# Second expert layer in quarters of the array, weight and bias setup on other engines, and a new order of the work

## What was changed

The second expert layer is made by four 64x64 products for each two of experts (rows and columns of the array in halves) in place of two 128x128 ones; for the second sequence the two experts come out in exchanged halves of the partitions, so `gb`, `w3` and `b2` have a second, exchanged copy (loaded with five more small transfers), and one semaphore tells of both banks. VectorE's six gating operations of a step stay, with their size. The bias rows of the third product are laid by GpSimd and finished by ScalarE and GpSimd. SyncE loads x as soon as the transposes that now come first of a pair's two have been done, and writes the gates out and brings them back in one step. The stages and the order of all engines' instructions in a step are drawn up anew (most of the diff; one example of a moved piece is shown), and four semaphores between VectorE's own operations are gone.

```diff
-        w3 = sb("w3", [128, J, C])
-        b3_in = sb("b3_in", [E, C])
+        w3 = sb("w3", [128, 2, J, C])
...
-            (w3[:, :, :], w["w3"]),
+            (w3[:, 0, :, :], w["w3"]), (w3[0:C, 1, :, :], w["w3"][C:2 * C]),
+            (w3[C:2 * C, 1, :, :], w["w3"][0:C]), (b2[:, 0, :], w["cols"][:, B2:B2 + J]),
+            (b2[0:C, 1, :], w["cols"][C:2 * C, B2:B2 + J]),
+            (b2[C:2 * C, 1, :], w["cols"][0:C, B2:B2 + J]),
         ]
+        weight_loads.append((b3[0:E, :], w["b3"][0:E]))
...
-                        sp.wait_ge(X_TURNED1.sem, X_TURNED1.at(p0 - 2))
+                        sp.wait_ge(X_TURNED0.sem, X_TURNED0.at(p0 - 2))
...
+                if on4:
+                    sp.wait_ge(GATES_COPIED.sem, GATES_COPIED.at(p4))
+                    sp.dma_start(spread[slot].rearrange("b e t -> (b e) t"), gateT[G:ROWS, slot, :]).then_inc(gates_out[slot], 16)
...
-                        of = half
+                        of = 1 - half
...
-                if on3:
-                    sp.wait_ge(GATES_COPIED.sem, GATES_COPIED.at(p3))
-                    sp.dma_start(spread[1 - slot].rearrange("b e t -> (b e) t"), gateT[G:ROWS, 1 - slot, :]).then_inc(gates_out[1 - slot], 16)
...
+                    pool.wait_ge(s_w, 16 * len(weight_loads))
+                    for part in range(3):
+                        pool.tensor_copy(b3_of[0:E, part * ROWS + G:part * ROWS + ROWS].rearrange("p (b e j) -> p b e j", b=2, e=E),
+                                         ident[0:E, 0:E].unsqueeze(1).unsqueeze(3).to_broadcast([E, 2, E, NT]))
+                    for e in range(E):
+                        half = slice(C * (e % 2), C * (e % 2) + C)
+                        i = pool.tensor_copy(
+                            b2_of[half, e // 2, 0:3 * ROWS].rearrange("p (c r) -> p c r", c=3)[:, :, G:ROWS].rearrange(
+                                "p c (b e j) -> p c b e j", b=2, e=E)[:, :, :, e, :],
+                            b2[:, 0, :][half, e // 2:e // 2 + 1].unsqueeze(2).unsqueeze(3).to_broadcast([C, 3, 2, NT]))
+                    i.then_inc(LAID.sem, 1)
...
-                    nc.tensor.matmul(bh[1][:, 0:T], w2[:, 0, :], e1[:, slot, 0, 1 * NT:2 * NT, :],
-                                     start=True, stop=True).then_inc(EXPERT2_PRODUCT_01.sem, 1)
...
+                        pe.wait_ge(EXPERT1_RELU_10.sem, EXPERT1_RELU_10.at(p4))
+                    pe.sem_inc(carrier)
+                    for b, odd in ((0, 0), (0, 1), (1, 1), (1, 0)):
+                        rows, at_ = slice(C * odd, C * odd + C), slice(C * (odd ^ b), C * (odd ^ b) + C)
+                        i = nc.tensor.matmul(bh[b][at_, 0:T], w2[rows, 0, C * odd:C * odd + C],
+                                             e1[rows, slot, 0, b * NT:(b + 1) * NT, :], start=True, stop=True)
+                    i.then_inc(EXPERT2_PRODUCT_0.sem, 1)
...
+                    pe.wait_ge(LAID.sem, LAID.at(0))
+                    nc.tensor.matmul(bk[0][:, 0:C], b3_of[:, :], b3[:, :], start=True, stop=False)
+                    for j in range(J):
+                        i = nc.tensor.matmul(bk[0][:, 0:C], b2_of[:, j, :], w3[:, 0, j, :], start=False, stop=j == J - 1)
+                    i.then_inc(B3.sem, 1)
...
+                            nc.tensor.matmul(bt[b * C:(b + 1) * C, 0:T], w3[:, b, j, :], e2g[:, 1 - slot, j, b * NT:(b + 1) * NT, :],
+                                             start=j == 0, stop=False, skip_group_check=True)
...
+                    act.wait_ge(OWN.sem, OWN.at("owned", 0))
+                    act.wait_ge(B3.sem, B3.at("mixed", 0))
+                    for j in range(NT):
+                        for b in range(2):
+                            i = nc.scalar.activation(b3_mix[:, j, b, :], bk[0][:, 0:C], ACT.Copy,
+                                                     scale=own_row[:, 2 * j + b:2 * j + b + 1])
+                    i.then_inc(B3.sem, 1)
+                    act.wait_ge(B3.sem, B3.at("spread", 0))
+                    nc.scalar.activation(b3_high[:, :, :, :], b3_mix[:, :, :, :], ACT.Copy).then_inc(B3.sem, 1)
+                    act.wait_ge(B3.sem, B3.at("high", 0))
+                    nc.scalar.activation(b3_minus[:, :, :, :], b3_high[:, :, :, :], ACT.Copy, scale=low_part[:, :]).then_inc(B3.sem, 1)
...
+                    dve.wait_ge(EXPERT2_PRODUCT_0.sem, EXPERT2_PRODUCT_0.at(p4))
+                    dve.wait_ge(gates_in[slot][0], moved(p4, slot, 2))
+                    V.scalar_tensor_tensor(out=e2g[:, slot, 0, 0 * NT:1 * NT, :].rearrange("p n t -> p (n t)"),
+                                           in0=bh[0][:, 0:T], scalar=b2_neg[:, 0, 0:1],
+                                           in1=gb[:, slot, 0, 0, :, :].rearrange("p n t -> p (n t)"),
+                                           op0=ALU.max, op1=ALU.mult)
...
+                    dve.wait_ge(gates_in[slot][1], moved(p4, slot, 2))
+                    V.scalar_tensor_tensor(out=e2g[:, slot, 0, 1 * NT:2 * NT, :].rearrange("p n t -> p (n t)"),
+                                           in0=bh[1][:, 0:T], scalar=b2_neg[:, 1, 0:1],
+                                           in1=gb[:, slot, 0, 1, :, :].rearrange("p n t -> p (n t)"),
+                                           op0=ALU.max, op1=ALU.mult).then_inc(GATED_01.sem, 1)
...
-                    V.tensor_reduce(low_part[:, :], ident[:, 2 * ROWS:3 * ROWS], AX, ALU.add, negate=True)
-                    V.tensor_reduce(row_of[:, :], ident[:, 0:3 * ROWS].rearrange("p (c r) -> p r c", c=3), AX, ALU.add
-                                    ).then_inc(B3.sem, 1)
-                    dve.wait_ge(B3.sem, B3.at("rows", 0))
-                    V.tensor_copy(b3[0:E, :], b3_in[:, :])
-                    V.tensor_scalar(b2_neg[:, :], b2[:, :], -1.0, None, ALU.mult)
-                    for part in range(3):
-                        here = slice(part * ROWS + G, part * ROWS + ROWS)
-                        for e in range(E):
-                            half = slice(C * (e % 2), C * (e % 2) + C)
-                            V.tensor_copy(b2_of[half, e // 2, here].rearrange("p (b e j) -> p b e j", b=2, e=E)[:, :, e, :],
-                                          b2[half, e // 2:e // 2 + 1].unsqueeze(2).to_broadcast([C, 2, NT]))
-                        V.tensor_copy(b3_of[0:E, here].rearrange("p (b e j) -> p b e j", b=2, e=E),
-                                      ident[0:E, 0:E].unsqueeze(1).unsqueeze(3).to_broadcast([E, 2, E, NT]))
-                    V.tensor_reduce(own_gate[:, :].rearrange("p (j b) -> p j b", b=2),
-                                    row_of[:, G:ROWS].rearrange("p (b e j) -> p j b e", b=2, e=E), AX, ALU.add
-                                    ).then_inc(B3.sem, 1)
-                    dve.wait_ge(B3.sem, B3.at("parts", 0))
-                    V.tensor_tensor(own_row[:, :].rearrange("p (j b) -> p j b", b=2),
-                                    own_gate[:, :].rearrange("p (j b) -> p j b", b=2),
-                                    row_of[:, 0:G].rearrange("p (b j) -> p j b", b=2), ALU.add).then_inc(B3.sem, 1)
-                if on1:
-                    dve.wait_ge(Q_NORM.sem, Q_NORM.at(p1))
-                    V.tensor_scalar(at[:, 0, :], bs[0:TP, AT0:AT0 + G], Q_LEAST, None, ALU.max).then_inc(Q_CLAMPED.sem, 1)
...
-                    V.tensor_tensor(b3_mix[:, :, :, :].rearrange("p j b c -> p (j b) c"), bk[0][:, 0:C].unsqueeze(1).to_broadcast([128, G, C]),
-                                    own_row[:, :].unsqueeze(2).to_broadcast([128, G, C]), ALU.mult).then_inc(B3.sem, 1)
-                    dve.wait_ge(B3.sem, B3.at("spread", 0))
-                    V.tensor_copy(b3_high[:, :, :, :], b3_mix[:, :, :, :]).then_inc(B3.sem, 1)
-                    dve.wait_ge(B3.sem, B3.at("high", 0))
-                    V.scalar_tensor_tensor(out=b3_parts[:, :, :, :].rearrange("p j b c -> p (j b c)"),
-                                           in0=b3_high[:, :, :, :].rearrange("p j b c -> p (j b c)"), scalar=low_part[:, :],
-                                           in1=b3_mix[:, :, :, :].rearrange("p j b c -> p (j b c)"), op0=ALU.mult, op1=ALU.add
-                                           ).then_inc(B3.sem, 1)
```

More of the change, by code:

```diff
@@ L184, in audio_tower @@
         SET = Chain(sem("setup"), "vw vwc bq bqc mean scaled centred bias low_bias high low")
[L185 removed]
+        B3 = Chain(sem("third_bias"), "mixed spread high minus parted")
+        OWN = Chain(sem("own_rows"), "rows chosen owned")
+        LAID = Done(sem("third_bias_laid"))
         WR2 = Done(sem("wr2_laid"))
@@ L375, in _ @@
             load(0, 0)
-            for dst, src in weight_loads:
+            for dst, src in weight_loads[:-1]:
                 sp.dma_start(dst, src).then_inc(s_w, 16)
             load(1, 1)
+            sp.wait_ge(s_fill, FILLS - 2)
+            for dst, src in weight_loads[-1:]:
+                sp.dma_start(dst, src).then_inc(s_w, 16)
             def step(s, slot, at_work):
@@ L478, in step @@
```

(114 more changed lines are left out.)

884 lines of the change are left out of this document (386 added, 498 removed).

## The computation

```python
h = depthwise_conv(x, w, stride=2) + b            # 5 taps, per channel
h = prelu(batch_norm_per_sequence(h))             # mean and var over (time, channels)
a = layernorm(h)
q, k, v = split(a @ W_qkv + b_qkv); q, k = centred(q), centred(k)
k2 = l2norm_over_tokens(k*k / sum(k*k)); q2 = l2norm(q*q / sum(q*q))
h = h + (v + q2 @ (k2.T @ v) / sqrt(N)) @ W_out + b_out
f = layernorm(h)
logits = softmax(relu(f @ router_w1 + b) @ router_w2 + b)      # 6 experts
w, i = top_k(logits, 2); w = softmax(w)
e = relu(f @ expert_w1 + b1); e = relu(e @ expert_w2 + b2); e = e @ expert_w3 + b3
out = h + sum over the two chosen experts of w * e
```

## Where the time went without the edit

| what | value |
|---|---|
| median of 3 runs (lowest, highest) | 349.24 us (348.65, 350.32) |
| the profiled execution: its own time | 347.89 us |
| the profiled execution: span | 346.1 us |
| PE, PEld (weight loads) busy | 302.2 us (87%), 206.1 us (60%) |
| DVE (VectorE) busy | 278.2 us (80%) |
| ACT (ScalarE) busy | 231.6 us (67%) |
| POOL (GpSimd) busy | 173.9 us (50%) |
| mean granted TensorE clock | 0.975 |
| chain that ended last, by engine | PE 75%, DVE 10%, ACT 5%, DMA 3% |

### Profiler output for the unedited kernel

The page is one execution under the profiler, slowest core; times in us unless marked ns, Lnnn a source line. Parts: engine busy times, 40 slices in busy tenths (PEclk is TensorE's granted clock), DMA queues, the critical chain, the costliest instruction groups (busy, mean ns, idle before and its releaser), DMA issues.

```text
span 346.1 us, 6652 instructions
## 1 busy us (share of the span) xinstructions
PE 302.2 (87%) x2096; PEld 206.1 (60%) x2096; DVE 278.2 (80%) x989; ACT 231.6 (67%) x536; POOL 173.9 (50%) x181
## 2 busy tenths in 40 slices
PE   1316667869999999999999999999999999998883
PEld 1215555747585858585858585858585857564341
DVE  6696638678989898989898989898989898765731
ACT  3234364579797979797979797979797978564320
POOL 0022364457575756565656565656565656553000
PEclk9999986689999999999999999999999999999999
DMA  4311000025352626272617261726162633425250
GB/s 109 81 39 34 17 2 0 2 66 116 73 131 64 143 68 137 48 157 61 141 42 160 58 144 44 158 51 151 44 158 46 156 87 71 100 59 131 70 116 22
DMA packets 43897, 29.02 MB, mean 84 GB/s; under 512 B 26888, under 2 KB 43880, under 8 KB 43880
## 3 DMA queue, kind: packets, MB, share of 16 engines
q1 hardware_dynamic: 43736, 28.80, 36.5%
q10 hardware_dynamic: 144, 0.01, 0.0%
HBM read 25.44 MB, written 3.36 MB: 83 GB/s over the span
## 4 chain that ended last, share of the span: by engine, by line
PE 75%; DVE 10%; ACT 5%; DMA 3%; issue 2%; POOL 2%; SPq 1%; DVEq 0%; ACTq 0%; POOLq 0%
PE bt L580 9%; PE bx L684 4%; PE bs L678 4%; PE bh L531 3%; PE bs L691 3%; PE bh L490 3%; PE bt L717 3%; PE bs L651 3%; PE bh L517 3%; PE bh L498 3%; PE bs L634 3%; PE bh L512 2%; PE bh L706 2%; DMA gb<-spread_gates 2%; PE bx L505 2%
## 5 line engine op out<-in xcount | busy, mean ns | idle before, releaser
L453 POOL TENSOR_TENSOR bn<-bn,minus_half 128x1 f32<-128x1 f32 x16 | 9.0, 561 | 55.0 <-DVE bn L1024 55.0
L580 PE MATMUL bt<-e2g,w 128*64 128x375 f32 x192 | 33.8, 486 | 1.2 <-DVE e2g L952 1.1
L449 POOL TENSOR_TENSOR hl<-t,hl 125x384 f16<-125x384 f32 x16 | 19.5, 1220 | 27.6 <-ACT hl L780 27.6
L427 POOL TENSOR_TENSOR at<-at,minus_half 125x6 f32<-125x6 f32 x16 | 21.3, 1333 | 19.5 <-DVE at L1124 19.5
L430 POOL TENSOR_TENSOR ln<-ln,minus_half 125x6 f32<-125x6 f32 x16 | 21.3, 1331 | 12.3 <-DVE ln L1156 12.3
L446 POOL TENSOR_TENSOR ln<-ln,minus_half 125x6 f32<-125x6 f32 x16 | 21.3, 1329 | 8.5 <-DVE ln L938 8.4
L580 PEld LDWEIGHTS bt<-e2g,w 128*64 128x64 f32 x192 | 12.3, 135 | 17.7 <-issue 15.1
L433 POOL TENSOR_TENSOR h<-hvb,att 125x384 f32<-125x384 f32 x16 | 18.7, 1166 | 7.9 <-DVE att L1189 7.9
L798 ACT ACTIVATE e_out<-bt 128x375 f32<-128x375 f32 x16 | 7.7, 484 | 21.9 <-PE bt L583 21.9
L822 ACT ACTIVATE yn<-y,bn 128x375 f32<-128x375 f32 x16 | 14.5, 903 | 11.6 <-DVE bn L1043 11.5
L742 ACT ACTIVATE xT<-bx 128x375 f32<-128x375 f32 x16 | 13.6, 851 | 10.4 <-PE bx L483 9.5
(11 more groups left out here) (256 smaller groups left out, 1095.5 us busy)
## 6 DMA issues: line engine op xcount, KB each, us to landing
gb<-spread_gates SPq DMA_DIRECT2D x64, 281.2 KB, 5.6
x_in<-x_dram SPq DMA_DIRECT2D x64, 93.8 KB
out_dram<-y_out SPq DMA_DIRECT2D x32, 93.8 KB
spread_gates<-gateT SPq DMA_DIRECT2D x16, 17.6 KB
const_in<-squares_const SPq DMA_DIRECT2D x1, 192.0 KB, 2.4
stack<-stack_dram SPq DMA_DIRECT2D x1, 192.0 KB
w<-w_dram SPq DMA_DIRECT2D x1, 192.0 KB
stack<-stack_dram SPq DMA_DIRECT2D x1, 96.0 KB
```

What stands on the lines that cost most here:

```text
L427: nc.gpsimd.tensor_tensor(at[:, 1, :], at[:, 0, :], minus_half[0:TP, :], ALU.pow).then_inc(Q_RLEN.sem, 1)
L449: nc.gpsimd.tensor_tensor(hl2[:, slot, :, 1, :], t2[:, slot, :, :], hl2[:, slot, :, 0, :], ALU.subtract).then_inc(LOW2.sem, 1)
L580: nc.tensor.matmul(bt[b * C:(b + 1) * C, 0:T], w3[:, j, :], e2g[:, slot, j, b * NT:(b + 1) * NT, :], start=j == 0, stop=False, skip_group_ ...
```

## A guess before measuring

The prediction took TensorE to bound full steps, with VectorE setting them after the change. From 349.2 us it took 8.5 for full steps and 4 for the start, added 1 for the drain: 337.7, said as 338, range 329 to 349.

## On the chip

Slower: a run takes 4.0% more time than it did.

The changed kernel takes 362.54 us (median of 4 runs, 361.32 to 366.22) against 349.78 us for the kernel before: a ratio of 1.0403, 95% interval 1.0365 to 1.0442. It is slower by 4%; the forecast was 338 us with a range of 329 to 349. The profiled execution took 366.22 us (span 364.3), the longest of the four; where the trace has about 18 us more than the trace of before, the medians have 12.8. So sizes read from these two traces are too large by 5.4 us in all.

The account below looks back on a forecast made before the run.

Parts of the forecast that it names:

- 8.5 us in full steps: Full steps: about 16.7 us each, 0.65 less than before, so 8.5 us over about 13 full steps.
- the drain gives back about 1 us: Drain: about 1 us is lost, since TensorE must now wait until both banks are gated.
- the clock is full there, so it gives nothing more: Full steps bound by TensorE, busy 17.35 of 17.36 us: its clock is already full, with no gain left.
- Quarters side by side: Second expert layer: four quarters need about 0.64 us, like one full product; three groups 1.9 us instead of 3.8.
- The strongest rival that the prediction named: Quarters run two at a time, 1.36 us for four; kernel about 352 us; slower by over 0.5%: 0.13.
- 15.4 was forecast: Full step: TensorE's step falls to about 15.4 us through the quarter products.
- VectorE sets the step at 16.7 us: Full step: VectorE's 15.99 us of operations stay, 0.70 us of small gaps stays, giving about 16.7 us.
- The wait of VectorE for GpSimd's power: Full steps: 0.67 us of VectorE's time without work, which a new order can fill.
- The start, expected 4 us shorter: First step: bias rows laid on GpSimd beside the rest, off VectorE's path, save 4 of 5.1 us.

## Looking back

### Why the prediction was wrong

The prediction took the changed kernel to gain 8.5 us in full steps and 4 us in the start and to lose 1 us in the drain. Measured, it is 12.8 us slower (362.54 against 349.78 us). The main cause is the drain: the last four steps took 67.0 us where the kernel before took 53.4, and 13.6 of the 18.2 us between the two traces lie there.

**The step that failed first: "the drain gives back about 1 us".** One term was priced, the wait until both banks are gated; the order of a whole step in the drain was not gone through. In the new order one pair's first, second and third expert layers follow each other in a single chain behind the output transposes of the pair before it, with little of other pairs between once the pipeline runs empty.

The runs and traces show three parts of the cost. The first is the clock: it was granted at 0.90, 0.80 and 0.70 in the last three steps, where the kernel before had 1.00, and the third layer's products took 4.0 us instead of 2.1 in the last step. With extra products that nobody reads put ahead of TensorE's waits the clock stayed at 1.00, the drain fell from 67.0 to 60.9 us and the median time by 4.0. The second is taking turns: a group of second-layer products fills both banks, so product, gating, product, gating alternate. With the middle group in free banks the kernel took 357.0 us instead of 362.5; its last step fell from 16.8 us to 11.2, of which about 2.2 us are the turns, the rest the clock, which was back at 1.00 there. The third is read from the traces and no run took it away: in the last step the first second-layer product begins 3.4 us after the output add of the pair before, and in the kernel before 1.0 us after. How the 13.6 us divide among the three is known for the last step only, about 3.3 us for the clock and 2.4 for the later first layer out of 6.7, and that is an estimate from two traces.

The sentence "the clock is full there, so it gives nothing more" was true of full steps and was left out for the rest. The Trainium skill says under "Perfetto Trace Analysis", section "Matmul Optimizations", that the "matmul engine dynamically scales power based on utilization, so it's important that matmuls execute back-to-back in batches"; the last step of this case agrees, 0.70 with the waits and 1.00 with extra products ahead of them.

**Quarters side by side.** Expected: 0.64 us for four, like one full product. Measured: 0.79 us in a full step (0.83 for the first group). The saving was there, at three quarters of the size (0.49 us of a group, 1.28 to 0.79, where 0.64 was expected): with full products put back in the new order alone, full steps took 18.0 us against 17.4 and the kernel 376.1 us against 362.5. The strongest rival that the prediction named, quarters that run only two at a time, would have needed 1.36 us for a group and is refuted; its other half, both banks released together, named a part of what happened, in a forecast of 352 us. "TensorE: Matmul & The Clock Gate" of the Trainium skill states in "Part 3: Packing small matmuls" that tiles at other places of the array overlap nearly whole, about one product's time plus some 4 ns for each further one, from tiles of 32 rows and columns. By that, an estimate for four is about 0.65 us, and the trace has 0.79, so it agrees that they overlap and not on the size. What the other 0.14 us are, no run here isolates. TensorE's busy time in a full step fell by 1.0 us, from 17.35 to 16.36, where 15.4 was forecast.

**VectorE sets the step at 16.7 us.** In the changed kernel this step of the argument failed: full steps took 17.43 us on average in its trace and 17.3 in two further ones (17.35 before). What held them was SyncE's order, which the prediction did not look at: the x loads come out behind the output store, which waits for the output add, and TensorE's next output needs that x to have been transposed. With the loads a step ahead, and nothing else changed, every full step took 16.7 or 16.8 us and the kernel 357.5 us. That this is the forecast number is partly luck: VectorE's operations took 15.5 us of the step, not 15.99, and it was without work for 1.2 us, not 0.70, of which 0.8 was the wait for TensorE's output transposes, and TensorE was busy for 16.3. VectorE alone does not set the step. The text on the change had the x loads go out earlier, judged by the transposes that they wait for, and not by what stands in front of them in the queue. The wait of VectorE for GpSimd's power, 7.4 us in 11 steps before, did go, as expected: the list of waits has no such row any more.

**The start, expected 4 us shorter, is 3.7 us longer in the trace.** The bias rows did leave VectorE's path. But five more transfers were put among the first loads, one of them behind the x loads of the second pair, and all weights are waited for with one semaphore: the first product of the weights began at 11.7 us before and at 18.8 after. Moving ScalarE's first tap, the operation that begins the convolution, ahead of that wait (from 20 to 11.9 us) brought the time from 357.5 to 356.4 us only, which is within the spread of the runs, and the first output no earlier, since VectorE's order waits for the weights too. That the later weights are the cause is argued from the traces; no run had the loads alone put back. The first output also moves by up to 3.7 us between runs of like order (98.0 to 101.7 us), and the stretches at the lower clock lie at other places in them, so the size is uncertain.

**The sum.** Loads ahead, the middle group in free banks and TensorE kept busy, taken together, gave 349.4 us, the time of the kernel before (ratio 0.9999, 0.9958 to 1.0039). Full steps then gain 7.1 us, as forecast within 1.5; 5.5 us in the drain and 4.0 in the start still stand against them. So taking the three away makes good the 12.8 us lost against the kernel before; alone they gave 5.0, 5.5 and 4.0 us, 14.5 in sum against 13.1 together. The forecast of 338 would have needed a start and a drain as short as that kernel's and then some.

### What to carry to other kernels

When a change redraws the order of all engines, price three things apart: a full step, the fill and the drain, and in the drain go through one step's chain with only the stages that are left, since what hides in a full step stands bare there. For every load ask what stands ahead of it in its queue and what that waits for: a load behind a store that waits for the end of the same step closes a ring. Waits of TensorE in a drain can cost its clock besides: here the last step ran at 0.70, and at 1.00 with extra products ahead of the waits. And before a forecast number that came true is credited to its argument, check its terms one by one.

### What the runs showed of the hardware

- Extra fp16 products whose results nobody reads, ahead of TensorE's waits, kept the granted clock at 1.00 through a drain where it had been 0.90, 0.80 and 0.70, and the time fell from 362.5 to 358.6 us.
- With full 128x128 products in place of quarters the clock stayed at 1.00 until 360 us, in steps of about the same length as those where it fell with quarters (17.1 and 16.2 us against 17.1 and 16.8). Why is left open: the places of the waits moved as well.
- Four fp32 quarters of 64x64 by 375 columns took 0.79 us together, against 0.64 us for one full product, and 1.56 us at the lower level of the clock.
- Of four x loads of 93.8 KB the fourth went out 4.7 us after the first directly behind two output stores of that size, against 2.3 us apart from them. The issues of the x loads (min, median and longest in ns), in the changed kernel:

```profile
L367 SPq DMA_DIRECT2D x_in<-x_dram x64: 261/964/3416, 1.2 to 266.2; - x64
```

and in the kernel before:

```profile
L370 SPq DMA_DIRECT2D x_in<-x_dram x64: 259/797/1472, 1.2 to 265.0; - x64
```
